# Rows of the expert units by one transfer, in another order of rows, with the row numbers loaded by SyncE

**Profiler page.** One profiled execution on the slowest core, in us unless ns is written; L12 is line 12 of the kernel. 1 busy time (PEld: TensorE's weight loads), 2 busy tenths in 40 slices (PEclk: granted clock), 3 DMA queues, 4 the chain that ended last, 5 costly groups with the idle time before them and its releaser, 6 DMA issues.

```text
span 444.2 us, 10450 instructions
## 1 busy us (share of the span) xinstructions
PE 405.7 (91%) x2870; PEld 341.6 (77%) x2870; DVE 305.1 (69%) x1174; ACT 199.8 (45%) x488; POOL 156.5 (35%) x215
## 2 busy tenths in 40 slices
PE   8699989999999999999988898886999999999963
PEld 7579777878869779787767787775899999999521
DVE  4889889888888878878867667622456555555327
ACT  3364555565554545543524243231444455554212
POOL 6340015013233250344434011443555555465400
PEclk9999999999999999999999999999899999999968
DMA  7449611254056231132222423422444444442665
GB/s 185 120 111 154 73 40 36 56 164 136 19 135 186 58 82 38 47 83 53 60 64 52 74 53 83 101 82 42 72 78 75 78 78 84 77 88 48 220 218 172
DMA packets 105013, 40.83 MB, mean 92 GB/s; under 512 B 68868, under 2 KB 97928, under 8 KB 104968
## 3 DMA queue, kind: packets, MB, share of 16 engines
q1 hardware_dynamic: 90480, 31.20, 32.4%
q0 software_dynamic: 4352, 8.99, 6.0%
q10 hardware_dynamic: 10136, 0.10, 1.3%
HBM read 21.78 MB, written 18.48 MB: 91 GB/s over the span
## 4 chain that ended last, share of the span: by engine, by line
PE 61%; DVE 20%; issue 7%; DMA 4%; ACT 4%; POOL 1%; SPq 1%; ACTq 1%; DVEq 0%; POOLq 0%
PE psA L1042 12%; PE psC L1053 11%; PE psB L875 7%; PE psB L863 5%; DVE stats L1352 2%; PE psB L1064 2%; DMA results<-nat,y_to 2%; PE psD L992 2%; DVE nt_a L1367 1%; POOL routed L714 1%; DVE nt_a L1366 1%; PE psB L865 1%; DVE rstd L1368 1%; PE psA L821 1%; PE psB L895 1%
## 5 line engine op out<-in xcount | busy, mean ns | idle before, releaser
L714 POOL DMA_INDIRECT routed<-send,slot x64 | 65.3, 1020 | 128.5 <-DMA routed<-send,slot 55.5
L723 POOL DMA_INDIRECT results<-nat,y_to x72 | 69.9, 971 | 85.6 <-DVE nat L1677 69.7
L1246 ACT ACTIVATE h1T<-psA,b1T 128x256 f32<-128x256 f32 x144 | 63.1, 474 | 65.8 <-PE psC L1053 49.1
L1042 PE MATMUL psA<-xuT,w_all 128*128 128x256 f32 x288 | 69.1, 383 | 2.8 <-issue 1.5
L1042 PEld LDWEIGHTS psA<-xuT,w_all 128*128 128x128 f32 x288 | 51.0, 191 | 10.3 <-issue 2.4
L1053 PEld LDWEIGHTS psC<-w_all,h1T 128*128 128x128 f32 x464 | 56.3, 192 | 2.2 <-ACT h1T L1246 0.8
L1053 PE MATMUL psC<-w_all,h1T 128*128 128x128 f32 x464 | 56.6, 275 | 0.6 <-ACT h1T L1246 0.6
L863 PE MATMUL psB<-xnT,w_l 128*128 128x512 f32 x64 | 34.4, 618 | 0.0
L875 PE MATMUL psB<-w_l,hg0T 128*128 128x128 f32 x256 | 32.7, 281 | 0.2 <-ACT hg0T L1181 0.2
L1181 ACT ACTIVATE hg0T<-psB,b1T 128x512 f32<-128x512 f32 x32 | 22.0, 688 | 22.8 <-PE psB L865 22.7
L875 PEld LDWEIGHTS psB<-w_l,hg0T 128*128 128x128 f32 x256 | 31.2, 192 | 1.1 <-ACT hg0T L1181 0.6
(11 more groups left out here) (287 smaller groups left out, 833.3 us busy)
## 6 DMA issues: line engine op xcount, KB each, us to landing
ring<-routed SPq DMA_DIRECT2D x152, 32.0 KB
inv<-inv_room SPq DMA_DIRECT2D x8, 512.0 KB, 4.1
w_all<-results SPq DMA_DIRECT2D x15, 256.0 KB, 5.0
routed<-ring SPq DMA_DIRECT2D x24, 130.0 KB, 7.5
n_room<-nT SPq DMA_DIRECT2D x8, 256.0 KB, 2.5
w_all<-in_L_ffn_W_dram SPq DMA_DIRECT2D x1, 2048.0 KB, 9.6
out_dram<-x_all SPq DMA_DIRECT2D x8, 256.0 KB, 2.3
results<-nat,y_to POOLq DMA_INDIRECT x72
```

Of the source, the lines that this page charges most:

```text
L714: pool.indirect_dma_start(routed[:, :], bass.IndirectOffsetOnAxis(ap=slot[par][:, c, t:t + 1], axis=0), send[par][:, c, t, :], None).then_ ...
L723: pool.indirect_dma_start(results[:, :], bass.IndirectOffsetOnAxis(ap=y_to[:, par, a:a + 1], axis=0), yw[:, par, a, :], None).then_inc(S[f ...
L1042: last = mm(psA[:, j // 2, (j % 2) * UNIT:(j % 2 + 1) * UNIT], w1_all[:, e, j * P:(j + 1) * P], xuT[:, :], start=True, stop=True)
L1246: f(h1T[:, j, :], psA[:, j // 2, (j % 2) * UNIT:(j % 2 + 1) * UNIT], ACT.Gelu, bias=b1T[:, n:n + 1]).then_inc(S["gelu_ready"], 1)
```

**Timings so far.**

| | us |
|---|---|
| median of 3 runs (444.95 to 447.6) | 447.39 |
| the profiled execution, its own time | 445.98 |
| its span in the trace | 444.2 |
| TensorE matmul busy | 405.7 (91%) |
| VectorE (DVE) busy | 305.1 (69%) |
| ScalarE (ACT) busy | 199.8 (45%) |
| GpSimd (POOL) busy | 156.5 (35%) |

**Computes.**

```python
def _L1_ffn_ref(x, Wg, W1, b1, W2, b2):          # x: tokens x 128; W1: 8 x 128 x 512; W2: 8 x 512 x 128
    logits = jnp.einsum('bsd,de->bse', x, Wg)
    P = jax.nn.softmax(logits, axis=-1)
    _, topk_idx = jax.lax.top_k(P, K)             # K = 2
    mask = jax.nn.one_hot(topk_idx, E, dtype=x.dtype).sum(-2)
    P_topk = P * mask
    P_norm = P_topk / (P_topk.sum(axis=-1, keepdims=True) + EPS)
    h = jax.nn.gelu(jnp.einsum('bsd,edf->ebsf', x, W1) + b1[:, None, None, :], approximate=False)
    y_e = jnp.einsum('ebsf,efd->ebsd', h, W2) + b2[:, None, None, :]
    return jnp.einsum('ebsd,bse->bsd', y_e, P_norm)

# the two blocks
xn = _layernorm(x); s = linear_attention(xn); g = _silu(_L0_ffn_ref(xn)); x = x + s * g
xn = _layernorm(x); s = test_time_training(xn); g = _silu(_L1_ffn_ref(xn)); x = x + s * g
```

**Modification.** A unit's rows come by one transfer where there were four. Within a 32-column block, the row p*8+b of the unit now stands in column b*32+p of the transposed unit, where row b*32+p stood before, so each partition receives 1 KB in one run from eight rows of 128 bytes each. The first products write column b*64+m of the transposed unit to column m*4+b of their result, so that each half of 128 holds rows 2p+a on partition p. The row numbers and weights are loaded in the same order (`(m a)` for `(a p)`), and that load moves from ScalarE's queue to SyncE's, behind each unit's rows. ScalarE's waits that belonged to it are gone.

```diff
--- before.py
+++ after.py
@@ -63,9 +63,7 @@
 COL_ID, COL_W = P, P + 1
 CHOICES = 2
 BLOCK = 32
-PIECES = P // BLOCK
-UNIT_IN = ("left_in", "right_in")
-PAIR_IN = 32
+TURNS = P // BLOCK
 SLOT = P // TILES
 PARTS = 3
 XBUFS = 5
...
@@ -493,23 +491,28 @@
                     sp.dma_start(routed[at:at + UNIT, :].rearrange("(a p) d -> p a d", p=P),
                                  ring[:, n + 1 if n else e % 2, :, :]).then_inc(prefilled, 16)
 
-            for name in UNIT_IN:
+            for name in ("unit_in", "to_in"):
                 sp.sem_inc(S[name], SEEDED[name])
 
             def load_unit(u, row):
+
+                wait_on(sp, "unit_in", u * 16)
+                sp.sem_inc(apart, 1)
                 if not isinstance(u, int) or u >= RING:
                     wait_on(sp, "xu_ready", u - RING + 1)
                     sp.sem_inc(apart, 1)
-                at = bass.ds(u % RING, 1)
-                rows = routed[bass.ds(row, UNIT), :]
-                for c in range(PIECES):
-                    name = UNIT_IN[c // 2]
-                    if c % 2 == 0:
-                        wait_on(sp, name, u * PAIR_IN)
-                    sp.dma_start(ring_x[c * BLOCK:(c + 1) * BLOCK, at, :]
-                                 .rearrange("p r (b e) -> p (r b) e", e=BLOCK),
-                                 rows[:, c * BLOCK:(c + 1) * BLOCK]
-                                 .rearrange("(b p) e -> p b e", p=BLOCK)).then_inc(S[name], 16)
+                sp.dma_start(ring_x[:, bass.ds(u % RING, 1), :],
+                             routed[bass.ds(row, UNIT), 0:P].rearrange("r (c e) -> c r e", e=BLOCK)
+                             ).then_inc(S["unit_in"], 16)
+
+            def load_to(u, row):
+
+                wait_on(sp, "to_in", u * 16)
+                sp.sem_inc(apart, 1)
+                wait_on(sp, "ring_free", u - TO_RING + 1)
+                sp.dma_start(ring_iw[:, bass.ds(u % TO_RING, 1), :, :].rearrange("p r a w -> p (r a) w"),
+                             routed[bass.ds(row, UNIT), COL_ID:].rearrange("(m a) w -> m a w", a=HALVES)
+                             ).then_inc(S["to_in"], 16)
 
             def work(step, g):
 
@@ -567,7 +570,9 @@
                     if k == 0:
                         wait_on(sp, "rows_landed", groups - 1)
                         sp.sem_inc(apart, 1)
-                    load_unit(k, k % E * REGION + k // E * UNIT)
+                    row = k % E * REGION + k // E * UNIT
+                    load_unit(k, row)
+                    load_to(k, row)
 
             first_pass(sp, work, unit_work)
             bounds = unit_bounds(sp)
@@ -576,15 +581,18 @@
             wait_on(sp, "rows_landed", groups)
             for e in range(E):
                 with sp.Fori(bounds[e], bounds[e + 1]) as u:
-                    load_unit(u, unit_row(u, e, bounds))
+                    row = unit_row(u, e, bounds)
+                    load_unit(u, row)
+                    load_to(u, row)
 
             load_unit(bounds[E], 0)
             load_unit(bounds[E] + 1, 0)
 
 
-            for name in UNIT_IN:
-                wait_on(sp, name, (bounds[E] + 2) * PAIR_IN)
-                sp.sem_inc(apart, 1)
+            wait_on(sp, "unit_in", (bounds[E] + 2) * 16)
+            sp.sem_inc(apart, 1)
+            wait_on(sp, "to_in", bounds[E] * 16)
+            sp.sem_inc(apart, 1)
 
             def load_results(c, to, signal):
                 for g in range(groups):
@@ -1039,8 +1047,9 @@
                     if j % 2 == 0:
 
                         wait_on(pe, "gelu_ready", (u - 1) * JF + j + 2)
-                    last = mm(psA[:, j // 2, (j % 2) * UNIT:(j % 2 + 1) * UNIT],
-                              w1_all[:, e, j * P:(j + 1) * P], xuT[:, :], start=True, stop=True)
+                    to = psA[:, j // 2, (j % 2) * UNIT:(j % 2 + 1) * UNIT].rearrange("h (m b) -> h b m", b=TURNS)
+                    last = mm(to, w1_all[:, e, j * P:(j + 1) * P], xuT[:, :].rearrange("d (b m) -> d b m", b=TURNS),
+                              start=True, stop=True)
                     if j % 2:
                         last.then_inc(S["hid_ps"], 1)
 
@@ -1109,7 +1118,6 @@
             f = nc.scalar.activation
 
             act.sem_inc(S["gelu_ready"], SEEDED["gelu_ready"])
-            act.sem_inc(S["to_in"], SEEDED["to_in"])
 
             def normalise(to, g, rstd, shift, first, signal):
                 for t in range(TILES):
@@ -1246,29 +1254,12 @@
                     f(h1T[:, j, :], psA[:, j // 2, (j % 2) * UNIT:(j % 2 + 1) * UNIT], ACT.Gelu,
                       bias=b1T[:, n:n + 1]).then_inc(S["gelu_ready"], 1)
 
-            def load_to(u, row):
-
-                wait_on(act, "to_in", u * 16)
-                act.sem_inc(apart, 1)
-                wait_on(act, "ring_free", u - TO_RING + 1)
-                act.dma_start(ring_iw[:, bass.ds(u % TO_RING, 1), :, :].rearrange("p r a w -> p (r a) w"),
-                              routed[bass.ds(row, UNIT), COL_ID:].rearrange("(a p) w -> p a w", p=P)
-                              ).then_inc(S["to_in"], 16)
-
-            def hid(u, e):
-                load_to(u, unit_row(u, e, bounds))
-
             def out(u, f, e):
                 if e is not None:
                     gelus(u + 1, e)
 
             def unit_work(what, k=0):
-                if what == "first":
-                    wait_on(act, "rows_landed", groups - 1)
-                    act.sem_inc(apart, 1)
-                elif what == "hid":
-                    load_to(k, k % E * REGION + k // E * UNIT)
-                elif what == "gelu":
+                if what == "gelu":
                     gelus(0, 0)
                 elif what == "out":
                     gelus(k + 1, (k + 1) % E)
@@ -1277,13 +1268,7 @@
 
             bounds = []
             first_pass(act, work, unit_work)
-            act.wait_ge(fill_in, 16 * E)
-            act.sem_inc(apart, 1)
-            wait_on(act, "rows_landed", groups)
-            act.sem_inc(apart, 1)
-            other_units(act, bounds, hid, out)
-            wait_on(act, "to_in", bounds[E] * 16)
-            act.sem_inc(apart, 1)
+            other_units(act, bounds, lambda u, e: None, out)
 
             f(silu_first[:, :], b1T[:, 0:1], ACT.Silu)
             for g in range(groups):
@@ -1633,9 +1618,8 @@
 
             def take(u):
 
-                for name in UNIT_IN:
-                    wait_on(dve, name, (u + 1) * PAIR_IN)
-                    dve.sem_inc(apart, 1)
+                wait_on(dve, "unit_in", (u + 1) * 16)
+                dve.sem_inc(apart, 1)
                 if not (isinstance(u, int) and u == 0):
                     dve.wait_ge(S["xuT_ready"], u)
                 v.tensor_scalar(xu[:, :].unsqueeze(1), ring_x[:, bass.ds(u % RING, 1), :],
```

More of the change, by code:

```diff
@@ L382, in two_block_kernel @@
             "s1_ready",
-            *UNIT_IN, "to_in",
+            "unit_in", "to_in",
             "ring_free",
@@ L395, in two_block_kernel @@
         )}
-        SEEDED = {"yb_ready": 1, "y_landed": 2, **{name: 1 for name in UNIT_IN}, "to_in": 1, "ring_free": TO_RING, "xu_ready": RING, "h1_free": JF,
+        SEEDED = {"yb_ready": 1, "y_landed": 2, "unit_in": 1, "to_in": 1, "ring_free": TO_RING, "xu_ready": RING, "h1_free": JF,
                   "gelu_ready": JF, "yw_ready": 1}
```

**Predicted.** The prediction took TensorE to bound the kernel where the change acts, with loads then setting the pace: 64 us in the loops and some 5 us among the first eight units, 447 + 69 = 516 us, between 465 and 555.

**Outcome.** Slower: a run takes 11.2% more time than it did.

The changed kernel takes 494.75 us (median; 493.75 to 499.2) beside 447.38 us for the kernel before in the same comparison: a ratio of 1.112, 95% interval 1.1064 to 1.1176. The profiled execution has a span of 492.6 us beside 444.2 us, 48.4 us more.

The account below looks back on a forecast made before the run.

Parts of the forecast that it names:

- the direction: Whole kernel: slower, at chance 0.78, against 0.12 faster and 0.1 within 1%.
- the mechanism: Load of a unit's rows: four column blocks outermost, dealt to only four of 16 DMA engines, so loads set the pace.
- TensorE bounds the loops before, and a load must stay under a unit's 3.52 us: Loops, 317 to 415 us: TensorE takes 3.52 us a unit for 28 units; a longer load sets the pace.
- A load was put at 5.7 us: Load of a unit's rows: 0.4 us issue, 3.6 us packets, about 1.4 us flight, some sharing with scatters: about 5.7 us.
- 64 us were forecast for the loops: Loops: loads set the pace, adding 29 x 2.2 = 64 us.
- The first eight units were to cost some 5 us: First eight units, where TensorE has other work: slower loads add some 5 us.
- About 2 us were to be saved by one issue in place of four and by ScalarE's relief: First load after the last scattered rows, about 1 us; with ScalarE's shed 0.41 us issue and waits, together perhaps 2 us.
- Spread columns in PSUM might slow the first products: First products of a unit: writing spread columns could slow them, adding to the slow side; no size given.

**Why the time rose: the direction and the mechanism held, the size of a load did not.**

- **Main cause.** The change makes the load of a unit's rows slower than the unit's products, and 30 loads in a row then set the pace: 5.05 us each where units came every 3.55 us, 45.0 us of the 48.4 us between the two profiled executions. The load is slow because its source has four column blocks outermost, and the transfer is dealt over the DMA engines by that dimension. During a load the DMA queue stood at 54 to 55 GB/s. With a single issue of 1024 pieces again, but 256 rows outermost at the source (pieces of 124 bytes for 128, the four of a row side by side), the kernel took 446.8 us and the queue reached 172 GB/s. With two transfers of two blocks each it stood at 27 GB/s and the kernel took 592.1 us. With four transfers of one block, which have the rows outermost and read a block's pieces in the changed kernel's order, it reached 83 GB/s. No record names the engines; that they were four, then two, is read from the halving.
- The Trainium skill (DMA: Bandwidth & Descriptors, "Why a DMA increments its semaphore by 16 and not by 1") says that a transfer from SyncE's queue uses the largest number of engines, up to 16, that divides the outermost sizes of both sides, and that these are always the lowest-numbered ones. The runs agree with the first: 54 GB/s fell to 27 when 4 became 2. They don't contradict the second, as the two transfers did not run side by side; which engines carried them no run here shows.
- **TensorE bounds the loops before, and a load must stay under a unit's 3.52 us.** Right. Once loads came every 5 us, no product was left on the chain in the loops; with the rows outermost at the source the products were back on it.
- **A load was put at 5.7 us; this term was mis-sized.** The prediction took 14 ns for a packet of 128 bytes, from the share of time that the queue's packets took before, and so 3.6 us for 256 pieces on one engine. The flat stretch of a load moved 54 to 55 GB/s: a quarter of that is 13.6 GB/s for one engine, 128 bytes in 9.4 ns, 2.4 us for 256 pieces. Packets overlap on an engine (the DMA share reached 1.28 in one run), so time taken by packets over their number is more than the time from one to the next. With 2.4 for 3.6 us the same sum gives 4.5 us, and from the start of its issue to its landing a load did take 4.4 to 4.8 us (one took 5.3). The sum lacked a further 0.5 us that SyncE needs between a landing and the next issue, which makes the 5.05 us. 64 us were forecast for the loops and 45.0 us came.
- **The first eight units were to cost some 5 us.** They cost 7.9 us: the first load of the loops was issued at 313.52 us where it had been 305.60 us. DVE, whose other work for the last groups stands behind the copies of the rows, waited 13.9 us for loads between 240 and 313 us, beside 5.4 us between 240 and 305 us before. With the rows outermost at the source that load was issued at 307.93 us, so most of the delay goes with the slow loads. The two waits, the changed kernel's first (us in total, times, longest):

```profile
...
DVE xu L1625 <- DMA ring<-routed: 13.9, 5, 3.8
...
```

```profile
...
DVE xu L1641 <- DMA ring<-routed: 5.4, 4, 1.8
...
```

- **The end gave back 4.5 us, which the sum lacked.** From DVE's copy of the last loaded unit to the end it is 27.5 us where it was 32.05 us. That the results' scatters and reads had less of a backlog is likely and wasn't tested.
- **About 2 us were to be saved by one issue in place of four and by ScalarE's relief.** Little or nothing was: with one issue and the row numbers on SyncE, but the rows outermost at the source, the time was 0.9985 of the kernel before (0.9959 to 1.001). The first load of the loops did get shorter in that run, 2.78 us from the start of its issue to its landing, where four issues and the flight took from 305.60 to 309.12 us before, 3.5 us.
- **Spread columns in PSUM might slow the first products.** They didn't: 385 ns beside 383 ns.

**What to carry to other kernels.**

Before merging transfers into one, look at the outermost dimension of both sides. Here four blocks outermost held the load at 54 to 55 GB/s, and splitting it in two along that dimension halved the rate to 27 GB/s. In the trace this shows as a flat, low rate for most of the transfer. Splitting into single blocks, with the rows outermost, lifted the ceiling, but count also what the issues cost the queue's engine: with four such transfers on two semaphores SyncE's issues and own steps alone made 5.2 us a unit, and the kernel took 498.6 us.

**What the runs showed of the hardware that was not expected.**

- A load in the new order costs SyncE more to issue: 0.59 to 0.65 us, with 256 pieces or with 1024, beside 0.33 us for the old ones of 256. In the new order the two sides of a transfer walk unlike dimensions; that this is the reason was not tested alone.
- A small issue behind the slow load holds the engine that issues it: on SyncE the row numbers' issue took 2.1 us behind the transfer with four blocks outermost and 0.58 us behind the one with the rows outermost. With the slow load kept and the row numbers on ScalarE's queue it took 0.6 us there. On SyncE it ended before the load landed, 412.24 beside 413.79 us in the rows below, so it cost nothing here.

```profile
...
409.10 0.65 SPq L504 DMA_DIRECT2D ring<-routed  x1
410.09 2.15 SPq L513 DMA_DIRECT2D ring_iw<-routed  x1
...
```

- The Trainium skill (PSUM — Partial Sum Buffer, "Specifications (TRN2)") says that any access pattern that isn't contiguous slows matmuls significantly. These f32 products of 256 columns, written four columns apart, took 385 ns beside 383 ns contiguous; for them the measurement decides.
